# Maxima split on GpSimd, GpSimd in step order, the expert blocks' table in three portions

## The diff under test

The four operations that split a unit's maxima move from VectorE to GpSimd; the transposition of the parts, and with it the copy and the load, comes two steps later in the list. GpSimd walks through the list of steps like the other engines. The table of early blocks is made in two portions of 8 blocks (after batches 0 and 1, and after batch 2) in place of one of 16. The ring of result buffers grows from 4 to 8. In the last steps the choice of experts is cut in two (`choose`, `pick`), the places come ahead of the scaling, which is cut in two as well, and all pads are stored by SyncE's queue, one at a time. Rows of `y_dram` lie so that a partition's tokens are adjacent; they are loaded by four transfers on two queues in place of eight on one.

```diff
-EARLY = (2 * (NB - 1) * T - NE * (P - 1)) // P // 4 * 4
+PORTION = (2 * 2 * T - NE * (P - 1)) // P // 4 * 4
+EARLY = 2 * PORTION
+YRING = 8
...
-        y_rows = of_block_area(4, E)
-        where = of_block_area(4, 1).bitcast(U32)
+        y_rows = of_block_area(YRING, E)
+        where = of_block_area(YRING, 1).bitcast(U32)
...
+        y_tok = y_dram.rearrange("(k p t) e -> p k t e", k=2, t=NT)
+        def load_results(queue, b):
+            if b < 2:
+                for k in range(YRING):
+                    queue.wait_ge(y_sent[k], 16 * len(range(k, NBLK, YRING)))
+            queue.dma_start(y_sb[:, :, tiles(b), :], y_tok[:, :, tiles(b), :]).then_inc(y_loaded[b], 16)
...
             def load_block(n):
-                if n == 0:
-                    sp.wait_ge(early_ready, 1)
-                    sp.wait_ge(rows_sent, 16 * 2 * QT * (NB - 1))
+                if n in FIRST_OF_TABLE:
+                    i = FIRST_OF_TABLE.index(n)
+                    sp.wait_ge(table_ready, 2 * i + 1)
+                    sp.wait_ge(rows_sent, 16 * 2 * QT * (2, 3, 4)[i])
...
-            split(1)
-            normalise(2)
-            split(2)
-            split(3)
-            normalise(3)
-            split(4)
-            split(5)
-            for b in range(NB - 1):
-                second_deviation(b)
-                second_norm(b)
-                send_rows(b)
+            add_products(1)
+            take_part0(1)
+            take_part1(1)
+            for what, n in STEPS:
+                if what == "stats":
+                    normalise(n)
+                elif what == "project" and n % 2:
+                    add_products(n // 2 - 2)
+                elif what == "round0":
+                    take_part0(n)
+                elif what == "round1":
+                    take_part1(n)
+                elif what == "split":
+                    split_maxima(n)
+                elif what == "out":
+                    second_deviation(n)
+                elif what == "norm2":
+                    second_norm(n)
+                elif what == "ranks":
+                    send_rows(n)
...
+            def split_maxima(u):
+                own, done = negmax[:, u % 2], 4 * u
+                pool.wait_ge(max_read, NM * (u + 1))
+                if u:
+                    pool.wait_ge(bank_filled, filled("shift", u - 1))
+                nc.gpsimd.tensor_copy(shift[:, 0], own).then_inc(shift_step, 1)
+                pool.wait_ge(shift_step, done + 1)
+                nc.gpsimd.tensor_tensor(shift_rest[:], own, shift[:, 0], ALU.subtract).then_inc(shift_step, 1)
+                pool.wait_ge(shift_step, done + 2)
+                nc.gpsimd.tensor_copy(shift[:, 1], shift_rest[:]).then_inc(shift_step, 1)
+                pool.wait_ge(shift_step, done + 3)
+                nc.gpsimd.tensor_tensor(shift[:, 2], shift_rest[:], shift[:, 1], ALU.subtract).then_inc(shift_step, 1)
+                pool.wait_ge(shift_step, done + 4)
...
             def maximum(m):
+                if n == 0 and u >= 2:
+                    dve.wait_ge(shift_step, 4 * (u - 1))
...
+SHIFT_LATER = 2
+TABLES = ((0, PORTION, True), (PORTION, PORTION, True), (EARLY, LATE_ROOM, False))
...
-    at = [(4 * (u + 1), "shift", u) for u in range(NU)] + [(4 * (u + 3) + 2, "heads", u) for u in range(NU - 1)]
+    at = [(4 * (u + 1) + SHIFT_LATER, "shift", u) for u in range(NU)] + [(4 * (u + 3) + 2, "heads", u) for u in range(NU - 1)]
...
-    at += [(41, "experts", 1), (57, "experts", 2), (68, "early table", 0)]
+    at += [(41, "experts", 1), (57, "experts", 2), (65, "table", 0), (69, "table", 1)]
...
-    for what, k in (("attn", 1), ("out", 1), ("norm2", 2), ("turn", 1), ("logits", 1), ("gate exp", 0), ("choose", 2),
-                    ("scale", 0), ("ranks", 1), ("late table", 0), ("pads", 1)):
+    for what, n, k in (("attn", 3, 0), ("out", 3, 1), ("norm2", 3, 2), ("turn", 3, 0), ("logits", 3, 1), ("gate exp", 3, 0),
+                       ("choose", 3, 1), ("pick", 3, 1), ("ranks", 3, 0), ("scale", 3, 0), ("scale others", 3, 1), ("table", 2, 0),
+                       ("pad", 0, 0), ("pad", 1, 0), ("pad", 2, 1), ("pad", 3, 0), ("pad", 4, 0), ("pad", 5, 1), ("pad", 6, 0),
+                       ("pad", 7, 0)):
         blocks(k)
```

More of the change, by code:

```diff
@@ L48 @@
 REGION = NB * T + P
-EARLY = (2 * (NB - 1) * T - NE * (P - 1)) // P // 4 * 4
+PORTION = (2 * 2 * T - NE * (P - 1)) // P // 4 * 4
+EARLY = 2 * PORTION
+assert EARLY <= (2 * 3 * T - NE * (P - 1)) // P
 NBLK = (2 * NB * T + NE * (P - 1)) // P
@@ L108, in constants @@
             P * np.arange(LATE_ROOM), np.tile(8.0 ** np.arange(4), LATE_ROOM // 4)]).astype(np.float32)[None],
-        "c_dest": (np.arange(2)[None, None] * NB * T + np.arange(NT)[None, :, None] * P
-                   + np.arange(P)[:, None, None]).astype(np.int32),
+        "c_dest": ((np.arange(2)[None, None] * P + np.arange(P)[:, None, None]) * NT
+                   + np.arange(NT)[None, :, None]).astype(np.int32),
         "c_pad": pad,
@@ L248, in build_block @@
         xn2_ready, route_step, gate_exp = sem("xn2_ready"), sem("route_step"), sem("gate_exp")
+        early_set = sem("early_set")
         taken_ready, rows_ready, place_ready = sem("taken_ready"), sem("rows_ready"), sem("place_ready")
-        best_found = sem("best_found")
+        best_found, rows_counted = sem("best_found"), sem("rows_counted")
         rows_sent = sem("rows_sent")
-        early_step, early_ready = sem("early_step"), sem("early_ready")
         table_step, table_ready = sem("table_step"), sem("table_ready")
@@ L257, in build_block @@
         hidT_ps, hidT_copied, down_done, y_ready = sem("hidT_ps"), sem("hidT_copied"), sem("down_done"), sem("y_ready")
-        y_sent = [sem(f"y_sent{k}") for k in range(4)]
+        y_sent = [sem(f"y_sent{k}") for k in range(YRING)]
         y_loaded = [sem(f"y_loaded{b}") for b in range(NB)]
@@ L352, in _, with pad @@
                         sp.dma_start(dst, src).then_inc(r_loaded, 16)
[L354 to L358, removed]
+            def pad(e):
+                sp.wait_ge(rows_counted, 1)
+                row = sp.value_load(free_row[0:1, e:e + 1], min_val=e * REGION, max_val=(e + 1) * REGION - P)
+                sp.dma_start(rows_dram[ds(row, P), :], c_pad).then_inc(pad_saved, 16)
             def load_block(n):
-                if n == 0:
-                    sp.wait_ge(early_ready, 1)
-                    sp.wait_ge(rows_sent, 16 * 2 * QT * (NB - 1))
+                if n in FIRST_OF_TABLE:
+                    i = FIRST_OF_TABLE.index(n)
+                    sp.wait_ge(table_ready, 2 * i + 1)
+                    sp.wait_ge(rows_sent, 16 * 2 * QT * (2, 3, 4)[i])
                 if n == EARLY:
-                    sp.wait_ge(table_ready, 2)
-                    sp.wait_ge(rows_sent, 16 * 2 * NT)
                     sp.wait_ge(pad_saved, 16 * (NE + 1))
@@ L378, in _ @@
                     load_block(n + 4)
[L379 to L387, removed]
+                elif what == "pad":
+                    pad(n)
+            for b in (0, 2):
+                load_results(sp, b)
             for b in range(NB):
@@ L465, in _ @@
             deviation(1)
-            split(0)
+            add_products(0)
+            take_part0(0)
+            take_part1(0)
             v_rows = v_aug[:, :, 0:QT * H * VR].rearrange("p s (n r) -> p s n r", r=VR)
@@ L469, in _ @@
             nc.gpsimd.memset(v_aug[:, :, QT * H * VR:], 0.0).then_inc(aug_filled, 1)
-            split(1)
-            normalise(2)
-            split(2)
-            split(3)
-            normalise(3)
-            split(4)
-            split(5)
-            for b in range(NB - 1):
-                second_deviation(b)
-                second_norm(b)
-                send_rows(b)
+            add_products(1)
[18 more added lines that the diff above has]
+                    send_rows(n)
             def send_result(n):
-                k = n % 4
+                k = n % YRING
                 pool.wait_ge(where_done, n + 1)
@@ L555, in exp_gate, with scale_rows @@
                 nc.scalar.activation(route[:, 2], route[:, 1], ACT.Exp).then_inc(gate_exp, 1)
-            def scale_rows(b):
+            def scale_rows(b, js):
                 act.wait_ge(xn2_ready, QT * (b + 1))
@@ L561, in scale_rows @@
                     act.wait_ge(rows_sent, 16 * 2 * QT * b)
-                for j in range(QT):
+                for j in js:
                     for k in range(2):
@@ L583, in _ @@
             round_part1(1)
[L584 to L588, removed]
             def copy_blkT(n):
@@ L627, in _ @@
                 elif what == "scale":
-                    scale_rows(n)
+                    scale_rows(n, range(0, 2))
+                elif what == "scale others":
+                    scale_rows(n, range(2, QT))
                 elif what == "experts":
                     load_experts(n)
-                elif what == "pads":
-                    pad_odd()
```

(106 more changed lines are left out.)

## The computation

```python
# attention, on layernorm(x)
q, k = rope(xn @ wq), rope((xn @ w_down) @ wk_up)
v = (xn @ w_down) @ wv_up
scores = where(allowed, einsum("bqhd,bkhd->bhqk", q, k) * scale, min)
x = x + einsum("bhqk,bkhd->bqhd", softmax(scores), v).reshape(B, T, E) @ wo
# experts, on layernorm(x)
scores = softmax(xf @ gate_w.T)
sel = top_k(scores + expert_bias, 2)
for e in range(8):
    out += score * ((silu(routed @ w1[e]) * (routed @ w3[e])) @ w2[e])   # tokens that chose e
x = x + out
```

## The kernel as it stood

| | before |
|---|---|
| median of 3 runs (lowest, highest) | 398.03 us (394.76, 398.23) |
| the profiled execution, and its span | 397.14 us, 395.0 us |
| TensorE matmul busy | 300.1 us (76%) |
| VectorE busy | 234.4 us (59%) |
| ScalarE busy | 163.6 us (41%) |
| GpSimd busy | 116.0 us (29%) |
| mean granted TensorE clock | 0.869 |
| idle of VectorE before L904 (`keep_where`), of it behind a store to `y_dram` | 34.5 us, 32.7 us |
| end of the span: load of `y_dram` in the chain, last addition | 385.92 to 390.83, 391.59 us |

### One profiled run, no edit

The page is one execution under the profiler, slowest core; times in us unless marked ns, Lnnn a source line. Parts: engine busy times, 40 slices in busy tenths (PEclk is TensorE's granted clock), DMA queues, the critical chain, the costliest instruction groups (busy, mean ns, idle before and its releaser), DMA issues.

```text
span 395.0 us, 6388 instructions
## 1 busy us (share of the span) xinstructions
PE 300.1 (76%) x1884; PEld 166.5 (42%) x1884; DVE 234.4 (59%) x705; ACT 163.6 (41%) x329; POOL 116.0 (29%) x124
## 2 busy tenths in 40 slices
PE   3764256978889896798858888869968699999920
PEld 1331022324435442344423343226845578778710
DVE  4549186678777888778786874613457133433405
ACT  1101000545447564465563655735652245444400
POOL 1413041135023410254002440430416444434420
PEclk9968556779999999899978996687997899999975
DMA  7024835321023113177000700011213322122028
GB/s 222 32 83 146 233 135 157 91 59 43 32 92 121 44 43 91 37 199 257 10 2 15 189 1 3 28 42 26 53 37 76 86 55 56 47 62 63 20 72 247
DMA packets 28888, 32.65 MB, mean 83 GB/s; under 512 B 4986, under 2 KB 26621, under 8 KB 28127
## 3 DMA queue, kind: packets, MB, share of 16 engines
q1 hardware_dynamic: 20936, 22.69, 20.1%
q10 hardware_dynamic: 5648, 5.34, 4.9%
q0 software_dynamic: 2272, 4.22, 3.3%
HBM read 23.64 MB, written 9.46 MB: 84 GB/s over the span
## 4 chain that ended last, share of the span: by engine, by line
PE 51%; DVE 20%; SPq 9%; DMA 9%; issue 6%; POOL 3%; ACT 1%; ACTq 1%; POOLq 0%; DVEq 0%
PE ps_b L1151 11%; DVE negmax L699 8%; PE ps_o L1063 7%; PE ps_a L1024 7%; PE ps_b L1047 6%; PE ps_a L1168 6%; SPq L304 4%; PE ps_a L1162 3%; DMA k_dram<-parts 2%; POOL rows_dram L460 2%; DMA stack<-shiftT 2%; PE ps_m L1071 2%; PE ps_m L992 2%; PE ps_b L988 2%; SPq L298 2%
## 5 line engine op out<-in xcount | busy, mean ns | idle before, releaser
L699 DVE TENSOR_REDUCE negmax<-ps_a 128x1 f32<-128x512 f32 (+3 forms) x176 | 108.3, 640 | 27.7 <-PE ps_a L1024 25.8
L540 ACT ACTIVATE work<-ps_b 128x1024 f32<-128x1024 f32 (+3 forms) x128 | 83.8, 703 | 85.7 <-PE ps_b L1047 85.0
L1024 PE MATMUL ps_a<-stack 96*128 96x512 bf16 (+3 forms) x256 | 69.9, 331 | 27.6 <-DVE negmax L699 24.3
L1047 PE MATMUL ps_b<-stack 99*128 99x512 bf16 (+3 forms) x256 | 61.5, 328 | 2.7 <-ACT work L540 1.9
L1151 PE MATMUL ps_b<-stack 128*128 x156 | 56.7, 488 | 1.1 <-ACT stack L594 0.7
L1024 PEld LDWEIGHTS ps_a<-stack 96*128 96x128 bf16 x256 | 22.3, 101 | 81.8 <-DVE negmax L699 63.7
L486 POOL DMA_INDIRECT y_dram<-stack x39 | 38.2, 980 | 54.6 <-DVE stack L915 45.0
L460 POOL DMA_INDIRECT rows_dram<-rows,place x32 | 31.2, 974 | 76.9 <-DVE place L810 68.1
L1063 PE MATMUL ps_o<-work,v_aug 128*32 128x128 f32 (+3 forms) x512 | 52.3, 484 | 0.0
L910 DVE TENSOR_TENSOR stack<-ps_b,stack 128x352 f32<-128x352 f32 x39 | 20.5, 525 | 26.9 <-ACT stack L600 26.6
L1168 PE MATMUL ps_a<-stack 128*128 (+1 forms) x234 | 33.9, 283 | 0.0
(11 more groups left out here) (147 smaller groups left out, 315.3 us busy)
## 6 DMA issues: line engine op xcount, KB each, us to landing
stack<-k_dram SPq DMA_DIRECT2D x27, 128.0 KB
stack<-q_dram SPq DMA_DIRECT2D x9, 384.0 KB
stack<-L_ffn_w ACTq DMA_DIRECT2D x2, 1408.0 KB, 15.8
stack<-rows_dram SPq DMA_DIRECT2D x39, 64.5 KB
stack<-y_dram SPq DMA_DIRECT2D x8, 256.0 KB, 4.8
k_dram<-parts SPq DMA_DIRECT2D x12, 128.0 KB, 1.8
q_dram<-parts SPq DMA_DIRECT2D x12, 128.0 KB, 1.8
stack<-c_qrows SPq DMA_DIRECT2D x3, 384.0 KB
```

The source lines that it names most:

```text
L540: nc.scalar.activation(prob[:, v % 2, 2 * j:2 * j + 2, 0:n], ps_b2[:, j, :, 0:n], ACT.Exp, scale=SCALE).then_inc(exp_done, 1)
L699: nc.vector.tensor_reduce(to[:, a:a + nh, qt], ps_a[:, m % 2, 0:nh * P * (qt + 1)].rearrange("p (a k) -> p a k", a=nh), AXX, ALU.max, nega ...
L1024: last = nc.tensor.matmul(ps_a[:, m % 2, a * keys:(a + 1) * keys], qs(b, h, qt * P, P, SHIFT_ROW), ks(b, h, 0, keys, SHIFT_ROW), start=Tru ...
L1047: last = nc.tensor.matmul(ps_b2[:, j, a, 0:T - kt * P], ks(b, h, kt * P, P, ROWS), qs(b, h, kt * P, T - kt * P, ROWS), start=True, stop=True)
```

## Measured

New time over old: 1.043, so slower.

The changed kernel takes 414.24 us (median of 4 runs, 411.78 to 417.42) against 398.13 us before (4 runs, 394.76 to 398.62): a ratio of 1.043, 95% interval 1.034 to 1.052. The profiled execution took 417.42 us, with a span of 415.5 us and a mean granted clock of 0.840 (before: 0.869). It is the slowest of the four, so the profiles lie 20.5 us apart where the medians lie 16.1.

What follows compares the result with a forecast made beforehand. The prediction had TensorE near its limit in attention, VectorE close behind, and TensorE alone pacing the expert blocks once nothing stalls them. Gains of 4 + 9 + 3 + 2 = 18 us gave 380 us, range 368 to 392.

Steps and rivals of the forecast that it cites:

- a gain of 4 us in attention: Attention: the split's wait removed, less the give-back, plus lighter VectorE work, gains about 4 us.
- 14 us behind it: Behind attention: 9 us at the blocks, 3 us from the early table, 2 us in the tail.
- the give-back of 10 us: Attention: a unit's split waits twice behind GpSimd's eight row stores, giving back 10 of the 13.4 us.
- TensorE's 13.4 us of waits: Attention: transposing the shifts two steps later removes TensorE's 13.4 us wait for VectorE's split of the maxima.
- 1 for a lighter VectorE: Attention: VectorE loses four small operations per unit, worth perhaps 1 us more.
- 9 for the result buffers: Expert blocks: eight buffers cover 10 us of stores; with the rearranged last batch, 9 us back.
- 3 for the table: First expert blocks: splitting the early table lets them go without the third batch's rows, gaining 3 us.
- 2 for the loads of the results: Tail after the blocks, 20 us: four result loads with longer runs on two queues save about 2 us.
- The size of the split on GpSimd: Attention: the four small operations moved to GpSimd, estimated at 3 to 4 us for a split.
- The rival: Attention: slow split and shift load miss their two steps in 16 units, 32 us lost, about 416 us; slower overall 0.04.
- The chance of 0.04 for slower: Whole kernel: chance given to a slower result, beside 0.90 for faster and 0.06 for within 1%.

## Review

### Why the prediction was wrong

**The main cause, and the step that failed.** Forecast were 380 us by a gain of 4 us in attention and 14 us behind it; measured were 414.24 against 398.13 us, with attention 23.6 us longer in the profiled executions. The failed step is the give-back of 10 us for a split that waits, twice, behind GpSimd's eight row stores. The mechanism was right and named ahead, and the two waits together came to 9.0 us, about what was given; but the kernel lost 16.9 us by them. With the stores issued right after the split in place of ahead of it, and nothing else different, it took 397.38 us. So the main cause of the slowdown is that the split stands behind the stores in GpSimd's order. The price left out what follows a wait. The first one stops TensorE and VectorE together for some 6 us, and TensorE's granted clock falls to its lower level meanwhile and stays there for another 6.3 us: four transpositions right behind the wait took 1.09 us in place of 0.63, and in 178 to 190 us the clock was 0.76, where it was 1.00 before the change. The Trainium skill's page "TensorE: Matmul & The Clock Gate" (What's actually happening) says that the array falls to 1.2 GHz when idle and runs at 2.4 GHz when warm; the trace agrees, with the 1.09 and 0.63 us.

**What was missed altogether.** Moving the transposition of the shifts two steps later was credited with taking TensorE's 13.4 us of waits away, and nothing was set against it. It did take them away; but at its new step the heads are transposed too, through the same bank of PSUM, so that these had to wait for VectorE to copy the shifts out: 14 waits, 16.4 us. The longest, 8.1 us, came about because at the end of attention VectorE's list has the choice of experts and then the first portion of the table (5.1 us) between the transposition and that copy. With the transposition placed one step later than before the change in place of two, the kernel took 405.57 us, 8.7 us less. With both orders mended it took 386.47 us: the two places in the lists cost 27.8 us. The prediction looked for what waits for the split, and not for who else needs the bank at the new step.

**The gains were too large as well.** Without its losses the change was to bring 28.4 us: 13.4 for TensorE's waits for the split, 1 for a lighter VectorE, 9 for the result buffers, 3 for the table, 2 for the loads of the results. With both orders mended it brought 11.7. So about half of the 34 us between forecast and result are losses, 27.8 in place of 10, and half are gains that did not come. The move of the split and of the transposition was counted at 13.4 and 1 us; with the split put back on VectorE at its old step, and the rest as changed, the kernel took 393.72 us, so that the move, ordered well, was worth 7; how much of it is the engine's and how much the later step's no run shows. Other waits came in place of the old one: with both orders mended, other products through the bank wait 6.0 us for the copy of the shifts, against 2.2 with the split on VectorE.

**The size of the split on GpSimd was wrong, without harm.** 3 to 4 us were estimated from a power of 128x4 elements (1.03 us) and a scaling of 128x128 (0.78 us). Neither is a cast or a subtraction of 128x16: the four take 1.05 us on GpSimd (57.29 to 58.34) and took 0.81 us on VectorE. Section 4.1 of the Trainium skill's "GPSIMD Engine Reference" gives two-input work there as about twice as slow; here a subtraction took 0.218 us against 0.176, 1.24 times as long, and the measurement decides.

**Nine us for eight result buffers: not found.** That VectorE waited for the stores of results was read rightly (32.7 us of its idle time before), and with eight buffers it no longer does. But from the first to the last block it takes 104.8 us against 105.4. With both orders mended, four buffers took 387.02 us and eight 386.47, no difference beyond the spread of the runs. The nine us were read from the number of instructions, 105 in 300 to 325 us against 154 in the next 25 us. But TensorE was busy for 20.17 of the first 25 us, at a clock of 0.89, and waited only 4.3 us for VectorE's results; so at most half of the nine us stood behind the results. And other waits came: for the last batch's routing (2.1 us for the choice and 1.5 us for the normalisation, where before the change it was 0.4 us for the choice), and for blocks' rows behind the pads, stores that fill up the end of each expert's rows and now all stand between the loads of blocks in one queue. With half of the pads on ScalarE's queue again the kernel went from 386.47 to 379.53 us, and the blocks from 102.8 to 99.6.

**Three us for the table in portions: found, but given back in part.** From the last heads' transposition to the first block it takes 2.7 us in place of 5.4. The first portion, though, is made near the end of attention and holds VectorE there. With the split back on VectorE at its old step, TensorE waits 4.9 us once for what VectorE does behind that portion, and the stretch up to the last heads takes 36.0 us against 33.9 before the change. No run moved the portion alone.

**Two us for the loads of the results: not found.** From the last block's first products to the end it is 22.5 us against 22.3. Four transfers of 512 KB took 6.5 to 6.8 us to land, where the eight of 256 KB took 4.8.

**The rival had the time, not the reason.** As the strongest way to a slower kernel the prediction named that the slow split and the load of the shifts miss their two steps in every unit, and gave it 416 us. The split was not slow, and TensorE waited for a load of shifts once, 4.2 us, so that the time fits by luck. The chance of 0.04 for slower was too small: two lists of steps were reordered against each other, and only one of the meetings was worked out.

### What to carry to other kernels

Before a small operation moves to an engine that works in order, list what stands ahead of it there at that step, and price the wait with the lower clock that TensorE comes back with, not by its length alone. When a step is moved in a list that all engines walk through, look at every engine's list at the new place: who needs the same bank there, and what lies between the product and the copy that frees it. And a wait that takes most of an engine's idle time is worth only what is left when the next wait takes its place.

### What the runs showed of the hardware

GpSimd does a cast of 128x16 elements in 0.20 us and a subtraction in 0.22 us, hardly slower than VectorE (0.17 and 0.18 us), although a power of 128x4 elements takes 1.03 us on it: the time of one small operation there does not tell that of another. And a wait of TensorE can cost more than its length: the two waits behind the row stores came to 9.0 us, and with them taken away, by order alone, the kernel was 16.9 us faster and the mean granted clock of the profiled execution 0.879 in place of 0.840. How much of the other 8 us is the clock's was not measured by itself. An estimate from the granted clock of windows of 2 us: behind the two waits TensorE stayed at the lower level for another 6.3 and 5.8 us, against 3.4 us in all at these places when the stores come behind the split. With 0.63 us at the upper level for what takes 1.09 at the lower, that is worth some 4 of the 8 us.
